# One triple of edge tiles through dense products instead of two, and the mask's overlays moved ahead of the first queries' low parts

## The diff under test

One triple of edge tiles, begun at unit 4 of the query and key projections, takes the dense way, where there were two, begun at units 2 and 8. 93 tiles are scattered into the four tables where there were 90. All three thirds of the overlays stand before the first scores are masked and before the second keys' low parts, and the first third stands before the first queries' low parts. The second queries' projection is cut after 15 of its 24 products, where it was cut after 8, for the first scores.

```diff
-TRIPLES = 2
+TRIPLES = 1
 STILES = ETILES - PER_UNIT * TRIPLES
 SUNITS = STILES // PER_UNIT
-TRIPLE_AT = (2, 8)
+TRIPLE_AT = (4,)
@@ VectorE
             split_ahead(8, 0)
             keys_lo(0, 0)
             split_ahead(8, 1)
-            queries_lo(0, 0)
...
             dve.wait_ge(based, NT * TRIPLES)
             dve.wait_ge(mask_in[0], 32)
             lay_over(0)
+            queries_lo(0, 0)
             dve.wait_ge(mask_in[1], 32)
             lay_over(1)
-            mask_scores(0, 0, 0)
-            keys_lo(1, 1)
             dve.wait_ge(mask_in[2], 32)
             lay_over(2)
-            mask_scores(0, 0, 1)
-            mask_scores(0, 0, 2)
+            for s in range(NT):
+                mask_scores(0, 0, s)
+            keys_lo(1, 1)
             split_ahead(8, 2)
@@ TensorE
-            inner(U_AT + 3, 1, (0, 8), q2_ready, 1)
+            inner(U_AT + 3, 1, (0, 15), q2_ready, 1)
             for s in range(NT):
                 scores(0, s)
-            inner(U_AT + 3, 1, (8, 24), q2_ready, 1)
+            inner(U_AT + 3, 1, (15, 24), q2_ready, 1)
```

## What the kernel has to compute

```python
q2, k2, v2 = ...                                 # two projections each, 384 x 1024
w = softplus(edge_type_weights)
mask = jnp.full((N, N), -jnp.inf)
mask = mask.at[src, dst].set(w[edge_type - 1])   # 12288 edges; the last one to a cell stays
mask = mask.at[idx, idx].set(jnp.where(jnp.isneginf(diag), w[3], diag))
scores = jnp.einsum('hnd,hmd->hnm', q2, k2) * scale + mask[None]
attn = jax.nn.softmax(scores, axis=-1)
out = jnp.einsum('hnm,hmd->hnd', attn, v2)
x = x + out.transpose(1, 0, 2).reshape(N, OUT_F) @ wo.T + bo
x = x + ffn(layernorm(x))
```

## Baseline

| what | value |
| --- | --- |
| profiled execution | 387.5 us, span 385.7 us |
| PE busy | 360.6 us (93%) |
| DVE busy | 303.2 us (79%) |
| POOL busy | 194.9 us (51%) |
| indirect scatters on POOL (L458) | 90, 98.6 us busy, 1095 ns mean |
| their idle time put down to issue | 22.9 us, 75 times |
| PE busy in 160 to 170 us, 170 to 180 us, 180 to 190 us | 10.00, 7.71, 6.78 us |

### Profiler output for the unedited kernel

One profiled execution on the slowest core, in us unless ns is written; L12 is line 12 of the kernel. 1 busy time (PEld: TensorE's weight loads), 2 busy tenths in 40 slices (PEclk: granted clock), 3 DMA queues, 4 the chain that ended last, 5 costly groups with the idle time before them and its releaser, 6 DMA issues.

```text
span 385.7 us, 6191 instructions
## 1 busy us (share of the span) xinstructions
PE 360.6 (93%) x1970; PEld 332.2 (86%) x1970; DVE 303.2 (79%) x831; ACT 210.1 (54%) x372; POOL 194.9 (51%) x174
## 2 busy tenths in 40 slices
PE   5799999999999999988699999999898998999795
PEld 5699988889999999987698898898886886898674
DVE  3998789878988995689687697886976788777736
ACT  2873443333424424434787788788875743864540
POOL 8736777777777676403244333432350100999300
PEclk9699999999999999999899999999999999899999
DMA  6956345433333333783931341333327352250004
GB/s 237 405 200 164 122 153 173 157 109 111 109 110 111 109 116 117 244 248 42 269 100 56 116 126 60 95 96 110 97 66 314 112 174 98 93 181 2 2 2 163
DMA packets 19277, 51.78 MB, mean 134 GB/s; under 512 B 5104, under 2 KB 6736, under 8 KB 19248
## 3 DMA queue, kind: packets, MB, share of 16 engines
q1 hardware_dynamic: 14832, 46.98, 36.6%
q0 software_dynamic: 3984, 3.98, 4.9%
q10 hardware_dynamic: 432, 0.44, 0.3%
HBM read 44.27 MB, written 3.98 MB: 125 GB/s over the span
## 4 chain that ended last, share of the span: by engine, by line
PE 64%; DVE 17%; ACT 7%; issue 7%; DMA 3%; DVEq 1%; ACTq 0%
PE bank L1191 27%; PE bank L1205 14%; PE bank L1425 8%; PE bank L1311 4%; DVE prob L983 3%; PE bank L1460 3%; DMA k_lo<-k_lo 2%; PE bank L1301 2%; ACT prob L602 2%; DVE k_lo L963 2%; PE bank L1288 2%; PE bank L1258 2%; ACT w_hi L505 2%; ACT q L596 2%; DVE stats L718 2%
## 5 line engine op out<-in xcount | busy, mean ns | idle before, releaser
L458 POOL DMA_INDIRECT table<-evalue,cell x90 | 98.6, 1095 | 38.6 <-issue 22.9
L505 ACT ACTIVATE w_hi<-stage 128x1024 fp32r<-128x1024 f32 x56 | 59.0, 1056 | 18.9 <-PE bank L1205 17.8
L475 POOL TENSOR_TENSOR w_lo<-stage,w_hi 128x1024 fp32r<-128x1024 f32 x14 | 33.6, 2398 | 62.5 <-ACT w_hi L505 62.5
L1191 PE MATMUL bank<-xt_hi,w_hi 128*128 128x384 f32 x184 | 61.6, 335 | 0.0
L1191 PE MATMUL bank<-xt_lo,w_hi 128*128 128x384 f32 x184 | 61.5, 334 | 0.0
L1191 PE MATMUL bank<-xt_hi,w_lo 128*128 128x384 f32 x184 | 61.5, 334 | 0.0
L709 DVE TENSOR_TENSOR w_lo<-stage,w_hi 128x1024 fp32r<-128x1024 f32 x39 | 46.6, 1196 | 6.0 <-ACT w_hi L505 6.0
L549 ACT ACTIVATE qk_hi<-bank,col 128x384 fp32r<-128x384 f32 x24 | 14.0, 582 | 62.9 <-PE bank L1191 62.9
L1191 PE MATMUL bank<-qk_hi,w_lo 128*128 128x384 f32 x128 | 43.5, 340 | 0.0
L1191 PE MATMUL bank<-qk_hi,w_hi 128*128 128x384 f32 x128 | 43.4, 339 | 0.0
L1191 PE MATMUL bank<-qk_lo,w_hi 128*128 128x384 f32 x128 | 42.9, 335 | 0.0
(11 more groups left out here) (166 smaller groups left out, 899.4 us busy)
## 6 DMA issues: line engine op xcount, KB each, us to landing
stage<-in_weights SPq DMA_DIRECT2D x64, 512.0 KB, 3.3
stage_b<-in_weights SPq DMA_DIRECT2D x8, 512.0 KB, 5.1
table<-zeros SPq DMA_DIRECT2D x4, 576.0 KB, 12.0
over<-table POOLq DMA_DIRECT2D x6, 384.0 KB, 6.5
xs<-in_x SPq DMA_DIRECT2D x3, 512.0 KB, 5.6
k_hi<-k_hi SPq DMA_DIRECT2D x8, 192.0 KB, 4.5
k_lo<-k_lo SPq DMA_DIRECT2D x8, 192.0 KB, 4.9
xs<-in_bo POOLq DMA_DIRECT2D x3, 512.0 KB, 11.0
```

Of the source, the lines that this page charges most:

```text
L458: pool.indirect_dma_start(out=table, out_offset=bass.IndirectOffsetOnAxis(ap=cell[:, t:t + 1], axis=0), in_=evalue[:, t:t + 1], in_offset= ...
L475: pool.tensor_tensor(w_lo[:, slot], stage[:, slot], f32(w_hi[:, slot]), ALU.subtract).then_inc(lo_ready, 1)
L505: nc.scalar.activation(w_hi[:, slot], stage[:, slot], ACT.Copy).then_inc(hi_ready, 1)
L1191: last = nc.tensor.matmul(dst[:, 0:NODES], wp[:, slot, w], ap[:, a0 + k], start=n == 0, stop=n == last_n)
```

## Measured

The edit hardly moved the run time (+0.49%).

The changed kernel takes 390.74 us (median of 20 runs, 386.77 to 392.63 us); the kernel before takes 387.88 us (median of 20, 387.3 to 390.32 us). The ratio of the comparison is 1.0049, with a 95% interval of 1.0029 to 1.007: slower. The quotient of the two medians is 1.0074, so the loss is some 0.3 to 0.7%. The spread is as telling as the median: 18 of the 20 runs of before lie between 387.3 and 388.6 us, while those of after fill nearly 6 us. The profiled execution of after took 387.18 us, the second fastest of its 20, so its trace shows the change at its best. A second profiled execution of the same code, further down, took 390.84 us.

What follows compares the result with a forecast made beforehand. TensorE bounds the kernel up to attention; after the tables land at 163.6 us VectorE sets the path, taking 11.6 us to about 175.2 us, 2.8 us earlier: 387.8 - 2.8 = 385.0 us, range 383.7 to 387.0 us.

Steps and rivals of the forecast that it cites:

- TensorE's side: Up to attention: three dense edge pieces of 1.06 us leave TensorE's chain, so all it paces comes 3.2 us earlier.
- when the tables are there: Before the overlays: table loads start at about 158.1 instead of 156.9 us; the first third lands at 163.6 us.
- the price of three scatters: On GpSimd: three more scatters cost 4.2 us, of which some 3 us comes back from waits for VectorE's cells.
- strongest way to lose: Scatters don't catch up: tables land 4.2 us later and slowly, VectorE's overlays run from about 168 to 179.6 us, making 389.4 us.
- The landing: Table loads: the first third lands about 5.5 us after issue, between the least and median landing, at 163.6 us.
- VectorE's work: From first overlay to next split: same work, about 11.6 us without small gaps, ending at about 175.2 us, 2.8 us earlier.
- The later stages: After VectorE's split: they should pass the 2.8 us gain on to the end, 387.8 to 385.0 us.

## Looking back

### Why the prediction was wrong

The prediction was 385.0 us, with a range of 383.7 to 387.0 us and a chance of 0.77 for faster. Measured were 390.74 us, slower than before by a ratio of 1.0049 (1.0029 to 1.007).

**The main cause.** The three more scatters make the four tables arrive too late for the first masks, while all that TensorE paces is ready 3.2 us earlier and only stands and waits. With the last three scatters left out of the changed kernel, it took 385.40 us instead of 391.68 us on the same chip (kernel before: 388.41 us). The single triple with the old order of the overlays already lost, at 389.99 us (ratio 1.0034, 1.0003 to 1.0064); the new order with two triples and 90 scatters took 388.65 us (ratio 0.9999, 0.9965 to 1.0033). So the loss comes from the scatters, and the order of the overlays doesn't bring it about by itself. Whether the new order adds to the loss once there are 93 scatters (391.68 against 389.99 us) the intervals don't settle. The traces agree on the cause: the chain of work that ended last, followed back from the end, goes through the scatters for 14 to 18% of the span in all five profiled executions with 93 of them, the fastest included, and for 1% at most in that of the kernel before and that of the new order with 90, where TensorE has 64 and 61% of it. How the lateness turns into lost time differs: in the three executions with late loads it is there at the end of the first masks (2.3 to 3.9 us), in a slow one with early loads most of it arose later, as told below.

**TensorE's side was right.** Three pieces of 1.06 us were to go, 3.2 us in all. The first keys' low parts on VectorE, which follow TensorE, start at 158.61 us where they started at 161.82 us: 3.2 us.

**The step that failed: when the tables are there.** Its first part is the price of three scatters. The prediction took 4.2 us for them, gave back some 3 us from scatters that had waited for VectorE's cells, and put the table loads at 158.1 us, 1.2 us later than before, as one number. Eight profiled executions show that it isn't one number. The times are us from each execution's start; the chain is the time from the first scatter to the first table load; the closing split is VectorE's split of weights right after the first masks and the second keys' low parts.

| kernel | chain | table loads issued | first overlay | closing split | span |
| --- | --- | --- | --- | --- | --- |
| before (90 scatters) | 131.8 | 156.9 | 167.25 | 177.98 | 385.7 |
| changed (93) | 132.4 | 157.5 | 164.3 | 177.20 | 385.4 |
| changed, another execution (93) | 132.2 | 157.6 | 166.4 | 178.11 | 389.1 |
| one triple, old order (93) | 135.3 | 161.0 | 170.2 | 180.74 | 387.9 |
| changed, queries' low parts ahead of the first overlay (93) | 135.3 | 160.7 | 169.8 | 180.28 | 388.9 |
| changed, 16 products of no use on TensorE ahead of the second queries' projection (93) | 135.4 | 160.5 | 169.3 | 181.89 | 390.8 |
| changed, two triples (90) | 131.8 | 157.5 | 165.2 | 178.56 | 386.9 |
| changed, last three scatters left out (90) | 131.5 | 156.6 | 163.7 | 176.81 | 385.0 |

Three more scatters made the chain 0.4 to 0.6 us longer in two executions and 3.5 us longer in three. The waits for cells did come back (5.5 us in all before, 1.7 us after). But each scatter also waits until the one four places before it, which went to the same table, has landed, and these waits grew from 2.7 us to between 3.3 and 4.6 us. All idle time between scatters was 31.1 us before and 30.0 to 31.0 us with 93. The rest is the rows and the end of the chain. The rows grew by 2.0 to 2.3 us in the two early executions and by 2.8 to 3.7 us in the three late ones. The wait for the last landings was 2.2 us before, 1.5 us in the early ones and 3.0 us in the late ones, whose last scatter took 1.33 us. The prediction had the late case as its strongest way to lose, with 389.4 us and a small chance; three of the five executions with 93 scatters were of that kind.

A scatter's row ends before its data is in DRAM: behind the last row GpSimd waited 1.46 to 3.02 us, and this wait stands in the row of the first table load. The Trainium skill says the same in "Perfetto Trace Analysis", under "DMA Instruction — SWDGE (GPSIMD)": the profiler's end is the last descriptor, and not the end of the move. This trace agrees, with a last row of 0.96 to 1.33 us ahead of those waits.

**The landing was mis-sized as well, and by no less.** The first third was to land 5.5 us after its issue, at 163.6 us. In the six executions in which VectorE stood and waited for it, it could start 6.8 to 9.1 us after the first issue: at 164.3 and 166.4 us in the two of the changed kernel with early loads, and at 169.3 to 170.2 us in the three with late ones. Before, the keys' copies were issued at 162.42 and 163.09 us, behind all the table loads; now TensorE is 3.2 us ahead and they go out at 159.20 and 159.88 us, among them. That the copies slow the loads is only argued, from the order of issue; no run moved the copies alone, and the rows are mixed: with the new order and two triples the copies went out behind all the loads, at 163.01 us and later, and yet one load took 12.0 us, the longest of all. An effect of the copies would fit what the Trainium skill states in "DMA: Bandwidth & Descriptors", section "SWDGE vs HWDGE vs iDMA": each DMA engine takes turns between the queues that GpSimd's and the other engines' DMAs feed.

**VectorE's work was sized right, but not its waits.** The same work was to take 11.6 us from the first overlay. From 166.4 to 178.1 us it took 11.7 us where the tables were no longer waited for; from 164.28 to 177.20 us it took 12.9 us, with 0.64 and 0.69 us of waiting for the second and third part of the tables. So even the execution with early tables gained 0.8 us there, and not 2.8. With 16 products of no use put on TensorE ahead of the second queries' projection it took 12.6 us, 0.96 us of it a wait for the first scores from TensorE.

**The later stages did not just pass it on.** Between the closing split and the end the eight executions differ by up to 3.8 us (207.2 us with one triple in the old order, 211.0 us in the second execution of the changed kernel). That second execution was 0.1 us behind the kernel before at the closing split, 2.8 us behind two sets of keys later (their low parts start at 211.87 against 209.11 us), and 3.4 us behind at the end. So late tables alone don't make its loss. The second keys' copy landed 11.8 us after its issue, and TensorE stood 2.2 us for it. This copy took 11.1 to 11.8 us in all six executions with the new order and 10.0 us in the two with the old one; why, no run shows. The granted clock was 0.72 from 192 to 198 us, but before had the same 0.72 from 186 to 192 us; from 360 to 370 us it was 0.83 where before had 1.00. The prediction had a clock cost nowhere. Over the 20 runs of the changed kernel a lower mean clock goes with a longer time: the five at 0.969 took 391.63 to 392.63 us, and the three at 0.981 took 387.18 to 389.10 us. Whether the gaps that the late tables open bring on the lower clock wasn't separated: with 2.8 us of TensorE's gap ahead of the second queries' projection filled by products of no use the kernel took 390.76 us, and 4.2 us of gap remained behind the filling.

**Moving the queries' low parts behind the first overlay was not the cause.** Put back ahead of it, the kernel took 390.43 us; TensorE's wait of 1.9 to 3.8 us for these low parts turned into one of 6.6 us for the first masks, in an execution with late loads.

### What to carry to other kernels

Where a serial chain on one engine (here 93 indirect DMAs on GpSimd) ends just before another engine needs its result, work moved onto that chain can cost nearly its full price (here 3.5 of 4.2 us), while what it frees elsewhere turns into waiting. Take the chain's end from more than one execution, and count the wait for the last DMA and the landing of what follows. The spread of the run times alone is no sure sign of such a chain: with the three scatters left out, four runs still lay 4.0 us apart. When an engine gets ahead, look at what it issues earlier: its copies may now stand among the transfers that the late side waits for.

### What the runs showed that was not expected

- The same chain of 93 scatters has two lengths in the five profiled executions: 132.2 and 132.4 us, or 135.3 to 135.4 us from the first scatter to the first table load, with nothing between. The three long ones each had a scatter of 2.0 us fourth from the end, which the two short ones had not. A long scatter near the end isn't enough for a long chain, though: the kernel before had one of 1.92 us next to last. Why it falls there in one execution and not in another, the traces don't show.
- Leaving out three scatters took off 6.3 us, more than the 4.2 us that they take on GpSimd. The two slower of these four runs had a mean clock of 0.980 and 0.976, and the two faster (383.56 and 384.01 us) had 0.986 and 0.985. The profiled execution is one of the slower two and is only 0.4 us shorter than the fast profiled one of the changed kernel, so where the faster ones gain isn't shown.
- The granted clock behind TensorE's gap ahead of the second queries' projection was 0.72 and 1.00 in two stretches of 6 us from 168 us on in one execution of the changed kernel, and 0.80 and 0.92 in the other, after gaps of 1.9 and 3.8 us: twice the gap, but no more time at the lower level.
